# A transformer block on one core: POOL's chain from statistics to normalising with one operation less per step and norm

**Profiler page.** One profiled execution on the slowest core, in us unless ns is written; L12 is line 12 of the kernel. 1 busy time (PEld: TensorE's weight loads), 2 busy tenths in 40 slices (PEclk: granted clock), 3 DMA queues, 4 the chain that ended last, 5 costly groups with the idle time before them and its releaser, 6 DMA issues.

```text
span 158.5 us, 5598 instructions
## 1 busy us (share of the span) xinstructions
PE 135.4 (85%) x2110; PEld 97.8 (62%) x2110; DVE 131.8 (83%) x273; ACT 88.3 (56%) x213; POOL 96.4 (61%) x169
## 2 busy tenths in 40 slices
PE   0477774695569997999999999999999999999992
PEld 0365423562366775766695767648568588958992
DVE  6658897879989999999999899999999999768211
ACT  3292634275966659799433685374329753181550
POOL 8888688935798983986798980189295003402400
PEclk9999779559978999999999999999999999999999
DMA  4986111203002034130120130004101014702031
GB/s 126 271 257 167 49 49 39 68 6 75 0 11 63 3 102 97 24 77 4 39 68 15 51 78 5 4 22 117 41 4 29 25 35 116 208 4 66 4 99 35
DMA packets 17786, 10.13 MB, mean 64 GB/s; under 512 B 2528, under 2 KB 16864, under 8 KB 17760
## 3 DMA queue, kind: packets, MB, share of 16 engines
q1 hardware_dynamic: 16560, 8.92, 21.1%
q10 hardware_dynamic: 1200, 0.85, 2.0%
HBM read 3.21 MB, written 2.10 MB: 33 GB/s over the span
## 4 chain that ended last, share of the span: by engine, by line
PE 59%; DVE 14%; issue 7%; ACT 5%; ACTq 3%; DVEq 0%
PE bank_o L1090 16%; PE bank_s L1080 14%; PE bank_s L1042 7%; PE bank_qk L1060 6%; PE bank_qk L1019 6%; PE bank_t L1067 4%; DVE eT L397 3%; ACTq L854 3%; DVE neg_max L387 2%; PE bank_o L1029 2%; PE bank_t L1074 2%; ACT expd L871 2%; ACT xn L830 2%; DVE swap_qk L370 2%; DVE shifted L390 2%
## 5 line engine op out<-in xcount | busy, mean ns | idle before, releaser
L1090 PE MATMUL bank_o<-w_sb,gelu 128*128 128x128 f32 x256 | 33.2, 278 | 0.0
L1080 PE MATMUL bank_s<-nT,w1s_sb 128*128 128x512 f32 (+1 forms) x80 | 32.2, 518 | 0.8 <-ACT nT L876 0.8
L1090 PEld LDWEIGHTS bank_o<-w_sb,gelu 128*128 128x128 f32 x256 | 30.9, 192 | 2.5 <-issue 1.6
L882 ACT ACTIVATE gelu<-bank_s 128x512 f32<-128x512 f32 (+1 forms) x40 | 19.6, 511 | 12.6 <-PE bank_s L1080 7.5
L871 ACT ACTIVATE expd<-shifted 128x1024 f32<-128x1024 f32 x16 | 16.7, 1055 | 15.1 <-DVE shifted L390 9.8
L725 POOL TENSOR_TENSOR sin_qk<-swap_qk,rope_sb 128x512 f32<-128x512 f32 (+1 forms) x14 | 16.8, 1200 | 8.9 <-issue 8.9
L397 DVE STREAM_TRANSPOSE eT<-expd 128x1024 f32<-128x1024 f32 x16 | 19.6, 1232 | 3.0 <-ACT expd L871 2.8
L390 DVE TENSOR_TENSOR shifted<-bank_s,neg_max 128x1024 f32<-128x1024 f32 x16 | 19.6, 1225 | 1.5
L387 DVE TENSOR_REDUCE neg_max<-bank_s 128x32 f32<-128x1024 f32 x16 | 19.3, 1206 | 1.3 <-PE bank_s L1042 1.1
L1042 PE MATMUL bank_s<-k_spread,qT 64*32 64x256 f32 x512 | 19.0, 413 | 1.2 <-DMA k_spread<-kT 1.2
L743 POOL TENSOR_SCALAR negm<-mv 128x4 f32<-128x4 f32 (+1 forms) x10 | 1.9, 193 | 29.1 <-DVE mv L435 29.0
(11 more groups left out here) (69 smaller groups left out, 247.3 us busy)
## 6 DMA issues: line engine op xcount, KB each, us to landing
x_sb<-x_in SPq DMA_DIRECT2D x7, 256.0 KB, 5.2
v_diag<-v_pad SPq DMA_DIRECT2D x24, 72.0 KB, 2.1
block_out<-x_sb SPq DMA_DIRECT2D x6, 256.0 KB, 2.8
k_spread<-kT SPq DMA_DIRECT2D x32, 32.0 KB, 1.9
v_diag<-v_pad SPq DMA_DIRECT2D x16, 36.0 KB, 1.9
w_sb<-w_in SPq DMA_DIRECT2D x2, 256.0 KB, 4.1
k_spread<-kT ACTq DMA_DIRECT2D x16, 32.0 KB
block_out<-x_sb SPq DMA_DIRECT2D x4, 128.0 KB, 2.0
```

The costliest lines, as they stand in the source:

```text
L882: nc.scalar.activation(gelu[m % 2][:, c, cols(lo, hi)], bank_s[:, c, cols(lo, hi)], ACT.Gelu_apprx_tanh).then_inc(b_g, hi - lo)
L1080: nc.tensor.matmul(bank_s[:, c, cols(lo, hi)], w1s_sb[:, P * c:P * (c + 1)], nT[:, cols(lo, hi)], start=True, stop=True).then_inc(b_h, hi ...
L1090: last = nc.tensor.matmul(bank_o[:, DIM * t:DIM * (t + 1)], gelu[m % 2][:, c, P * t:P * (t + 1)], w2_sb[:, c, :], start=(c == 0 and t == l ...
```

**Timings so far.**

- median of three runs: 158.97 us (157.89 to 159.01)
- profiled execution: its own time, its span: 160.32 us, 158.5 us
- PE busy: 135.4 us, 85% of the span
- DVE busy: 131.8 us, 83%
- POOL busy: 96.4 us, 61%, 169 instructions
- ACT busy: 88.3 us, 56%
- mean granted TensorE clock: 0.955 of full speed

**Reference program.**

```python
def layer_norm(x, scale=None):
    mu = jnp.mean(x, axis=-1, keepdims=True)
    var = jnp.var(x, axis=-1, keepdims=True)
    y = (x - mu) * jax.lax.rsqrt(var + EPS)
    return y * scale if scale is not None else y
...
# x (128, 32, 128), t_emb (128, 1, 128); NH = 16 heads of KD = 8; MLP = 512
scale = t_emb @ w_scale
offset = t_emb @ w_offset
h = layer_norm(x) * scale + offset
q = h @ wq / jnp.sqrt(d)
...
k = (h @ wk).reshape(b, l, NH, KD).transpose(0, 2, 1, 3)
v = (h @ wv).reshape(b, l, NH, KD).transpose(0, 2, 1, 3)
q = rotary_pos_emb(q)
k = rotary_pos_emb(k)
a = jax.nn.softmax(jnp.einsum('bhik,bhjk->bhij', q, k), axis=-1)
y = jnp.einsum('bhij,bhjv->bhiv', a, v)
...
x = x + y @ wo
h2 = layer_norm(x, mlp_ln_scale)
h2 = jax.nn.gelu(h2 @ w1) @ w2
return x + h2
```

**Modification.** In `x_inv_sigma` (steps 0 and 1) the negation of the mean is issued after the sum of variance and epsilon instead of before it. In `x_inv_sigma_sums` (steps 2 to 7) POOL no longer makes the negated mean: ACT's pass over x has a scale of -1/128, so its accumulated sum is the negated mean itself, and POOL's square of it and its scaling of the sum of squares stand side by side under one semaphore. In the second norm the negation is left out, and normalising subtracts the mean as DVE wrote it instead of adding its negative. The order of the calls in every engine's program is the same.

```diff
         rstd_x = sb("rstd_x", [P, TILES])
         shift_x = sb("shift_x", [P, TILES])
         square_x = sb("square_x", [P, TILES, DIM])
-        sum_x = sb("sum_x", [P, TILES])
         sumsq_x = sb("sumsq_x", [P, TILES])
         sqeps_x = sb("sqeps_x", [P, TILES])
         msq_x = sb("msq_x", [P, TILES])
         stats = sb("stats", [P, ST, 6])
         mv = sb("mv", [P, ST, 2])
-        negm = sb("negm", [P, ST])
         veps = sb("veps", [P, ST])
         rstd = sb("rstd", [P, ST])
         xn = sb("xn", [P, ST, DIM])
...
         s_mv = [sem(f"mean_var_done{m}") for m in range(STEPS)]
         s_sums = {m: sem(f"x_sums_done{m}") for m in XA}
         s_moments = sem("x_moments_done")
-        s_msq = sem("x_mean_squared")
         s_veps = sem("var_eps_done")
         s_rstd = sem("rstd_ready")
         s_nshift = sem("norm_shift_ready")
...
         def parts_done(m, hi, j):
             return done(m, hi) if m in SPLIT else done(m, ST if j == 0 else 2)
 
+        def mean_of_residual(m, t):
+            return mv[:, t, 0:1]
+
 
         def landed(m, i):
             return LANDED * SLOTS * sum(i < parts(n) for n in range(m % 2, m + 1, 2)) if m >= 0 else 0
...
                 after(dve, b_n, done(m, lo))
                 after(dve, b_nT_ps, done(m - 1, hi))
                 for t in range(lo, hi):
-                    last = nc.vector.tensor_scalar(xn2[:, t, :], x1_sb[:, ST * m + t, :], negm[:, t:t + 1],
-                                                   rstd[:, t:t + 1], ALU.add, ALU.mult)
+                    last = nc.vector.tensor_scalar(xn2[:, t, :], x1_sb[:, ST * m + t, :], mean_of_residual(m, t),
+                                                   rstd[:, t:t + 1], ALU.subtract, ALU.mult)
                 last.then_inc(b_n, hi - lo)
 
             def rotate_dve(m, j, lo=0, hi=ST):
...
             def x_inv_sigma(m, lo=0, hi=ST):
                 k = tiles(m, lo, hi)
                 pool.wait_ge(s_mv[m], hi)
-                nc.gpsimd.tensor_scalar(negm_x[:, k].unsqueeze(2), mv_x[:, k, 0:1], -1.0, 0.0, ALU.mult, ALU.add)
                 nc.gpsimd.tensor_tensor(veps_x[:, k].unsqueeze(2), mv_x[:, k, 1:2], eps_sb[:, lo:hi].unsqueeze(2),
                                         ALU.add).then_inc(s_veps, hi - lo)
+                nc.gpsimd.tensor_scalar(negm_x[:, k].unsqueeze(2), mv_x[:, k, 0:1], -1.0, 0.0, ALU.mult, ALU.add)
                 pool.wait_ge(s_veps, done(m, hi))
                 nc.gpsimd.tensor_tensor(rstd_x[:, k], veps_x[:, k], half_neg[:, lo:hi], ALU.pow).then_inc(s_rstd, hi - lo)
                 pool.wait_ge(s_rstd, done(m, hi))
...
                 k = tiles(m, lo, hi)
                 n = ST * XA.index(m) + hi
                 pool.wait_ge(s_sums[m], 2 * hi)
-                nc.gpsimd.tensor_scalar(negm_x[:, k], sum_x[:, k], -1.0 / DIM, 0.0, ALU.mult,
-                                        ALU.add).then_inc(s_moments, hi - lo)
+                nc.gpsimd.tensor_tensor(msq_x[:, k], negm_x[:, k], negm_x[:, k], ALU.mult).then_inc(s_moments, hi - lo)
                 nc.gpsimd.tensor_scalar(sqeps_x[:, k], sumsq_x[:, k], 1.0 / DIM, EPS, ALU.mult,
                                         ALU.add).then_inc(s_moments, hi - lo)
                 pool.wait_ge(s_moments, 2 * n)
-                nc.gpsimd.tensor_tensor(msq_x[:, k], negm_x[:, k], negm_x[:, k], ALU.mult).then_inc(s_msq, hi - lo)
-                pool.wait_ge(s_msq, n)
                 nc.gpsimd.tensor_tensor(veps_x[:, k], sqeps_x[:, k], msq_x[:, k], ALU.subtract).then_inc(s_veps, hi - lo)
                 pool.wait_ge(s_veps, done(m, hi))
                 nc.gpsimd.tensor_tensor(rstd_x[:, k], veps_x[:, k], half_neg[:, lo:hi], ALU.pow).then_inc(s_rstd, hi - lo)
...
             def mlp_inv_sigma(m, lo=0, hi=ST):
                 pool.wait_ge(b_mv, done(m, hi))
                 after(pool, b_n, done(m - 1, hi))
-                nc.gpsimd.tensor_scalar(negm[:, lo:hi].unsqueeze(2), mv[:, lo:hi, 0:1], -1.0, 0.0, ALU.mult, ALU.add)
                 nc.gpsimd.tensor_tensor(veps[:, lo:hi].unsqueeze(2), mv[:, lo:hi, 1:2], eps_sb[:, lo:hi].unsqueeze(2),
                                         ALU.add).then_inc(b_veps, hi - lo)
                 pool.wait_ge(b_veps, done(m, hi))
...
                 after(pool, b_n, done(m, lo))
                 after(pool, b_nT_ps, done(m - 1, hi))
                 for t in range(lo, hi):
-                    last = nc.gpsimd.tensor_scalar(xn2[:, t, :], x1_sb[:, ST * m + t, :], negm[:, t:t + 1],
-                                                   rstd[:, t:t + 1], ALU.add, ALU.mult)
+                    last = nc.gpsimd.tensor_scalar(xn2[:, t, :], x1_sb[:, ST * m + t, :], mean_of_residual(m, t),
+                                                   rstd[:, t:t + 1], ALU.subtract, ALU.mult)
                 last.then_inc(b_n, hi - lo)
 
             for u in range(2):
...
                                                 bias=shift_x[:, n:n + 1], scale=rstd_x[:, n:n + 1])
                 last.then_inc(s_xn, hi - lo)
 
+
             def x_sums(m, lo=0, hi=ST):
                 act.wait_ge(s_x[m][0], LANDED)
                 for t in range(ST * m + lo, ST * m + hi):
                     nc.scalar.activation(square_x[:, t, :], x_sb[:, t, :], ACT.Square,
                                          accum_out=sumsq_x[:, t:t + 1]).then_inc(s_sums[m], 1)
-                    nc.scalar.activation(x1_sb[:, t, :], x_sb[:, t, :], ACT.Identity,
-                                         accum_out=sum_x[:, t:t + 1]).then_inc(s_sums[m], 1)
+                    nc.scalar.activation(x1_sb[:, t, :], x_sb[:, t, :], ACT.Identity, scale=-1.0 / DIM,
+                                         accum_out=negm_x[:, t:t + 1]).then_inc(s_sums[m], 1)
 
             def load_table(function, n):
 

```

More of the change, by code:

```diff
@@ L36 @@
 LANDED = 16
+ZEROED = (1, 1)
 PARTNER = [i ^ 8 for i in range(32)]
@@ L40, with build @@
 XA = (2, 3, 4, 5, 6, 7)
-def build(nc, x, cond, w_scale, w_offset, wqk, wv, wo, ln_scale, w1, w2, rope, identity, out):
+def build(nc, x, cond, w_scale, w_offset, wqk, wv, wo, ln_scale, w1, w2, rope, identity,
+          out):
     ctx = ExitStack()
@@ L239, in place_k @@
                 if m < 2:
-                    sp.wait_ge(s_kzero[u][g], 1)
+                    sp.wait_ge(s_kzero[u][g], ZEROED[u])
                 for j in range(SLOTS * g, SLOTS * (g + 1)):
@@ L251, in place_v @@
                     sp.wait_ge(s_vones, 1)
-                    sp.wait_ge(s_vzero[u], 1)
+                    sp.wait_ge(s_vzero[u], ZEROED[u])
                 for b in range(TILE_BATCHES):
@@ L851, in place_k_act @@
                 if m < 2:
-                    act.wait_ge(s_kzero[u][g], 1)
+                    act.wait_ge(s_kzero[u][g], ZEROED[u])
                 for j in range(SLOTS * g, SLOTS * (g + 1)):
```

**Outcome.** New time over old: 1.041, so slower.

The changed kernel took 165.28 us (median of four runs, 164.66 to 166.0) where the kernel before took 158.99 us beside it (157.89 to 159.09): 6.3 us more, a ratio of 1.041 with a 95% interval of 1.036 to 1.047. The profiled execution took 164.94 us with a span of 163.0 us. That of before took 160.32 us, 1.2 us more than the longest of those runs, so the two traces differ by 4.6 us and the medians by more. Executions over 1.5% longer than the fastest of the same kernel are left out of every ratio here, so a ratio is not always that of the two medians.

A forecast was written before the change was run, and what follows sets the result against it. The chain of waits was taken as 59% PE and 14% DVE, with no line of POOL; 158.97 - 0.15 - 0.2 - 0.1 gave about 158.5 us, with 157.1 to 159.7 us in 8 of 10 cases.

The forecast's parts named there:

- replaces an addition of the same shape: In the second norm's normalising pass, subtracting the mean instead of adding its negative was counted as free.
- 0.34 us was foreseen: In POOL's statistics chains from ACT's sums, one dependent step fewer: 0.34 us in each of 7 calls, about 2.4 us.
- from 62 us on an earlier operand only waits longer in its buffer: From 62 us on TensorE works nearly throughout in its own order, DVE from 98 to 108 us aside; earlier operands gain nothing.
- The small gains: PE's wait for POOL's normalised tile, 0.15 us; ACT's wait for POOL's shift at start, 0.2; mid-kernel, keys rotated sooner, 0.1.
- The strongest way to a slower kernel: POOL's earlier normalising and rotating lengthen DVE's passes, or key transfers meet others: 159.6 us in all.

**Why the prediction was wrong.**

The main cause is one operation in one pass. Where POOL normalises the second norm, the change subtracts the mean instead of adding its negative, and on POOL that pass takes 794 ns for a tile of 128 columns instead of 447 ns. With this subtraction alone put into the kernel before, the time went to 165.71 us beside 160.00 us of the unchanged kernel (ratio 1.038, 1.028 to 1.047); with everything else of the change and an addition in its place, which reads the mean from the same new address and leaves out its sign, the ratio was 1.001 (0.995 to 1.007).

**The step that failed.** The prediction counted the subtraction as free because it "replaces an addition of the same shape". That held on DVE, where the same pass took 344 ns before and after. On POOL it was 347 ns more for each of 30 tiles, 10 us of its work in all.

**What was right, and did not matter.** The removed operations left POOL's chain as foreseen. From the first operation on ACT's sums to the variance it is 34.63 - 34.12 = 0.51 us instead of 35.09 - 34.26 = 0.83 us (0.32 us less; 0.34 us was foreseen). In the second norm of step 6, from the first operation to the pass it is 138.32 - 136.84 = 1.48 us instead of 134.60 - 132.98 = 1.62 us. So 0.14 us was saved ahead of a pass that then took 3.12 us for four tiles instead of 1.73 us: the saving is a tenth of the loss.

**Why 1.4 us more on an engine that is busy for two thirds of the span reached the end.** The prediction said that from 62 us on an earlier operand only waits longer in its buffer. That tells nothing of a later one. The spare time stands in the trace of the kernel before: POOL's passes for steps 1 to 6 (start us, us), and the weight loads of TensorE's transposes that read them.

```profile
64.61 1.74 POOL L755 TENSOR_SCALAR xn<-x_sb,negm,rstd 128x128 f32<-128x128 f32 x4
...
80.31 2.24 POOL L755 TENSOR_SCALAR xn<-x_sb,negm,rstd 128x128 f32<-128x128 f32 x4
...
86.82 1.73 POOL L755 TENSOR_SCALAR xn<-x_sb,negm,rstd 128x128 f32<-128x128 f32 x4
...
106.83 1.90 POOL L755 TENSOR_SCALAR xn<-x_sb,negm,rstd 128x128 f32<-128x128 f32 x4
...
115.95 2.22 POOL L755 TENSOR_SCALAR xn<-x_sb,negm,rstd 128x128 f32<-128x128 f32 x4
...
134.60 1.73 POOL L755 TENSOR_SCALAR xn<-x_sb,negm,rstd 128x128 f32<-128x128 f32 x4
```

```profile
66.73 0.58 PEld L1074 LDWEIGHTS bank_t<-ident,xn 128*128 128x128 f32 x4
...
83.09 0.47 PEld L1074 LDWEIGHTS bank_t<-ident,xn 128*128 128x128 f32 x4
...
89.69 0.47 PEld L1074 LDWEIGHTS bank_t<-ident,xn 128*128 128x128 f32 x4
...
108.84 0.42 PEld L1074 LDWEIGHTS bank_t<-ident,xn 128*128 128x128 f32 x4
...
118.28 0.45 PEld L1074 LDWEIGHTS bank_t<-ident,xn 128*128 128x128 f32 x4
...
136.93 0.47 PEld L1074 LDWEIGHTS bank_t<-ident,xn 128*128 128x128 f32 x4
```

A load follows the end of its pass by 0.38, 0.54, 1.14, 0.11, 0.11 and 0.60 us. In the trace after, where POOL is always last, it follows by 0.11 or 0.12 us, so some 0.1 us is the signal's way and the spare time was between nothing and 1.0 us, 2.2 us in six steps. The six passes of the changed kernel are 7.9 us longer together (3.13, 3.64, 3.12, 3.12, 3.37 and 3.12 us) and their chains 0.9 us shorter. That leaves 7.9 - 0.9 - 2.2 = 4.8 us of waiting. The loads of the changed kernel, with the idle time before each in brackets, waited 5.5 us, and the matmuls of the same transposes 4.4 us, for which the profile names POOL's tile:

```profile
66.29 0.42 PEld L1074 LDWEIGHTS bank_t<-ident,xn 128*128 128x128 f32 x4 [1.04 <-issue]
...
83.50 0.42 PEld L1074 LDWEIGHTS bank_t<-ident,xn 128*128 128x128 f32 x4 [0.93 <-issue]
...
90.74 0.42 PEld L1074 LDWEIGHTS bank_t<-ident,xn 128*128 128x128 f32 x4 [0.61 <-issue]
...
111.77 0.42 PEld L1074 LDWEIGHTS bank_t<-ident,xn 128*128 128x128 f32 x4 [1.22 <-issue]
...
122.26 0.42 PEld L1074 LDWEIGHTS bank_t<-ident,xn 128*128 128x128 f32 x4 [0.99 <-issue]
...
141.55 0.42 PEld L1074 LDWEIGHTS bank_t<-ident,xn 128*128 128x128 f32 x4 [0.70 <-issue]
```

From the start of step 1's pass to that of step 7's, 64.61 to 148.31 us before and 63.04 to 152.76 us after, the kernel takes 83.7 and 89.7 us. These 6.0 us are nearly the 6.3 us between the medians. TensorE's idle time in the stretch grew from 0.9 to 6.0 us; its busy time grew too, by 1.0 us, and why is not shown. With the second norm alone put back the same stretch took 83.7 us. The two traces as a whole differ by less, because step 1's pass starts 1.57 us earlier in the changed kernel's, at a mean granted clock of 0.968 where the trace of before has 0.955. How much of this head start is the shorter chains and how much the clock stays open.

**The small gains** of 0.15, 0.2 and 0.1 us that made the forecast of 158.5 us did not show in the time. One showed in its wait: ACT waited 3.0 us for POOL's shift at the start instead of 3.2 us. The strongest way to a slower kernel that was named, POOL's earlier work falling on DVE's passes (159.6 us), was not the mechanism and too small. Whether the rest of the change costs or saves something below 2% stays open: with the first norm changed and the second put back the ratio was 1.013 (1.004 to 1.022), while with the negation left out as well and an addition it was 1.001.

**What to carry to other kernels.**

Before one operation is replaced by its equal in mathematics, look for a row of that very operation on that very engine; a row of another engine or of another operation does not price it. And where an engine is off the path, read how long its result lay waiting before it was used: that spare time, here 0 to 1 us a step, is what a longer pass may spend before the whole kernel pays.

**What was not expected of the hardware.**

POOL's two-operation pass with scalars by partition takes 447 ns for 128 x 128 float32 elements with add and multiply, and 794 ns with subtract and multiply. For 64 columns it is 393 and 581 ns, so by these two sizes the subtraction costs some 2.5 ns a column ((347 - 188) / 64) and some 30 ns besides. DVE takes 344 ns with either. POOL's one subtraction in the kernel before, between two tensors of 128 x 4 elements, takes 0.20 us, as its additions of that size do; if it cost 2.5 ns a column too, an estimate, that would be 10 ns, so this row could not price the wide pass. The rows of POOL can be trusted here: four subtracting passes in a row took 3.12 us from the first start to the last end, 0.78 us each, and four adding ones 1.73 us, 0.43 us each. The Trainium skill, Perfetto Trace Analysis, section GPSIMD Engine Instruction, advises to time that engine by the spacing of successive starts rather than by reported durations; by that rule the trace agrees with the 794 and 447 ns of the rows within 4%.

The Trainium skill, GPSIMD Engine Reference, section 2.1 (Instruction dispatch), says of an addition of two tensors there (POOL) that the engine's microcode runs it as "an ordinary for-loop". If the pass with two scalars is such a loop too, it could well cost differently from one operation to the next; that this is the reason no run here shows. Nor did a run try a subtraction as the second operation, or between two tensors of this size.
